# Values of a differential self-attention: computed once per tile and set out by transfers, instead of computed four times and masked

## The diff under test

Each tile's values are now one product of 128 rows by 256 columns, copied to a plain buffer `vsb` (by VectorE for tile 0, by ScalarE for tile 1). Sixteen transfers per tile, each of 32 partitions by four pieces of 16 numbers, carry the parts that belong to each head into `vblk`, which GpSimd has zeroed once. The replicated activations, the mask and the masking are gone. `dpv` waits for the transfers; so do the writers of buffers that share memory with `vsb` (`lat` for the first tile's, `ownT` for both). The transfers of tile 0 stand in SyncE's queue before the loads of `w12T`, those of tile 1 after them. All four orders are other lists than before.

```diff
-        x_rep = view(sc, 0, BT, 4, Q)
+        vsb = [view(lat, 0, 2 * D), view(qblk, 4 * P, 2 * D)]
...
-        on = view(vblk, 0, 2, P)
+        on = view(kblk, 0, 2, P)
...
+            def spread_values(t):
+                sp.wait_ge(consts_ready, 1)
+                if t:
+                    wait_filled(sp, ("dpv", t - 1))
+                wait_copied(sp, ("vd", t))
+                for b in range(BT):
+                    for j in range(4):
+                        m, h = divmod(j, 2)
+                        load(vblk[Q * j:Q * j + Q, b].rearrange("p (m g h) d -> p m g h d", m=2, g=G)[:, m, :, h, :],
+                             vsb[t][Q * b:Q * b + Q].rearrange("p (m g h d) -> p m g h d", m=2, g=G, h=2)[:, m, :, h, :], vblk_loaded)
...
             for i, (what, e) in enumerate(raw):
+                if what == "w12T" and e == 0:
+                    spread_values(0)
...
+            spread_values(1)
...
+                nc.gpsimd.memset(vblk[:], 0.0)
...
             def xT_(k, t):
                 key = ("xT", k, t)
-                src = bank(key)[:, 0:P]
-                if k != 1:
-                    copy_job(key, xT[:, P * t:P * t + P], src)
-                    return
-                wait_filled(act, key)
-                step(nc.scalar.activation(xT[:, P * t:P * t + P], src, ACT.Copy))
-
-                copied(nc.scalar.activation(x_rep, broadcast(src.rearrange("p (b q) -> p b q", q=Q), 2, 4), ACT.Copy), key)
+                copy_job(key, xT[:, P * t:P * t + P], bank(key)[:, 0:P])
...
+            def dval(t):
+                if t:
+                    wait_filled(act, ("scores0", B - 1, G - 1))
+                copy_job(("vd", t), vsb[t], bank(("vd", t))[:, 0:2 * P])
+
             def ownT_(t):
+                act.wait_ge(vblk_loaded, 16 * 4 * BT * NT)
...
-            def dval(t):
-                for i in range(2):
-                    key = ("vd", t, i)
-                    wait_filled(dve, key)
-                    copied(nc.vector.tensor_tensor(vblk[:, 2 * i:2 * i + 2], bank(key).rearrange("p (b n d) -> p b n d", b=2, d=16),
-                                                   broadcast(broadcast(maskv[:], 1, 2), 3, 16), ALU.mult), key)
...
             def lat_(t):
...
+                dve.wait_ge(vblk_loaded, 16 * 4 * BT)
...
             def dval(t):
-                for i in range(2):
-                    key = ("vd", t, i)
-                    wait_bank_free(pe, key)
-                    for m in range(2):
-
-                        ins = mm(bank(key)[:, T * m:T * m + T], x_rep[:, 2 * i + m].rearrange("p j q -> p (j q)"), ws[:, 2, :])
-                    filled(ins, key)
+                key = ("vd", t)
+                wait_bank_free(pe, key)
+                filled(mm(bank(key)[:, 0:2 * P], xT[:, P * t:P * t + P], ws[:, 2, :]), key)
...
             def dpv(t):
                 wait_copied(pe, ("daT", t))
-                wait_copied(pe, ("vd", t, 1))
+                pe.wait_ge(vblk_loaded, 16 * 4 * BT * (t + 1))
```

More of the change, by code:

```diff
@@ L43 @@
 PE_ORDER = """
[L44 to L73, removed]
@@ L74 @@
-hid1.0.7 y1.0.5 linout.1 y1.0.6 y1.0.7 xT.6.1 b1.0 hid1.1.0 hid1.1.1 hid1.1.2 gate1.1 y1.1.0 hid1.1.3 y1.1.1
-hid1.1.4 y1.1.2 hid1.1.5 y1.1.3 hid1.1.6 y1.1.4 y1.1.5 hid1.1.7 y1.1.6 cwT1.1 y1.1.7 b1.1
+start prep.0.0 prep.0.1 prep.0.2 prep.1.0 scores0.0.0 weight.w2T.0 prep.1.1 prep.1.2 prep.2.0 scores0.0.1
+scores0.0.2 scores0.0.3 scores0.1.0 scores0.1.1 scores0.1.2 bcast.0 scores0.1.3 bcast.1 prep.2.1 prep.2.2
+weight.w13T.0 p0T.0.0 weight.w13T.1 p0T.0.1 weight.w13T.2 weight.w13T.3 weight.w13T.4 p0T.0.2 weight.w13T.5 p0T.0.3
@@ new lines @@
+prep.3.0 weight.w13T.6 weight.w13T.7 p0T.1.0 av0.0.0 av0.0.1 av0.0.2 rows prep.3.1 prep.3.2 prep.4.0 p0T.1.1
+weight.w13T.8 p0T.1.2 prep.4.1 weight.wkT.0 prep.4.2 prep.5.0 p0T.1.3 weight.wkT.1 av0.0.3 av0.1.0 av0.1.1 av0.1.2
+scores0.2.0 scores0.2.1 scores0.2.2 scores0.2.3 scores0.3.0 scores0.3.1 scores0.3.2 scores0.3.3 prep.5.1
+weight.m12.0 p0T.2.0 p0T.2.1 prep.5.2 weight.w11T.0 p0T.2.2 prep.6.0 av0.1.3 av0.2.0 sums0.0 p0T.2.3 prep.6.1
+weight.w2T.1 p0T.3.0 p0T.3.1 p0T.3.2 p0T.3.3 prep.6.2 weight.w11T.1 weight.w11T.2 weight.w2T.2 av0.2.1 av0.2.2
@@ new lines @@
+av0.2.3 av0.3.0 scores0.4.0 scores0.4.1 scores0.4.2 scores0.4.3 scores0.5.0 scores0.5.1 scores0.5.2 scores0.5.3
+spread0.0 av0.3.1 av0.3.2 av0.3.3 p0T.4.0 p0T.4.1 p0T.4.2 prep.7.0 weight.w11T.3 out0.0 p0T.4.3 p0T.5.0 av0.4.0
+av0.4.1 av0.4.2 xT.1.0 scores0.6.0 scores0.6.1 scores0.6.2 scores0.6.3 dproj.0 dval.0 prep.7.1 prep.7.2 dscore.0
+p0T.5.1 lam_rows p0T.5.2 weight.woT.0 p0T.5.3 weight.w11T.4 weight.w11T.5 weight.w11T.6 weight.w11T.7 weight.g.0
+av0.4.3 av0.5.0 scores0.7.0 scores0.7.1 scores0.7.2 scores0.7.3 p0T.6.0 daT.0 p0T.6.1 av0.5.1 dpv.0 av0.5.2 av0.5.3
@@ new lines @@
+weight.w12T.0 p0T.6.2 weight.w12T.1 p0T.6.3 p0T.7.0 av0.6.0 av0.6.1 av0.6.2 sums0.1 doT.0 p0T.7.1 weight.w12T.2
+dout.0 av0.6.3 spread0.1 p0T.7.2 xT.2.0 p0T.7.3 gate0.0 hid0.0.0 weight.w12T.3 hid0.0.1 hid0.0.2 hid0.0.3 av0.7.0
+av0.7.1 av0.7.2 av0.7.3 cwT0.0 weight.w12T.4 hid0.0.4 y0.0.0 hid0.0.5 y0.0.1 hid0.0.6 y0.0.2 out0.1 y0.0.3 hid0.0.7
+weight.w12T.5 hid0.0.8 weight.w12T.6 weight.w12T.7 y0.0.4 y0.0.5 xT.1.1 dproj.1 y0.0.6 y0.0.7 xnT.0 y0.0.8 dval.1
+dscore.1 lat.0 xnT.1 q1.0.0 q1.0.1 qkp.0.0 qkp.0.1 scores1.0.0 ownT.0 scores1.0.1 ownS.0 scores1.0.2 scores1.0.3
@@ new lines @@
+scores1.1.0 xnT.2 scores1.1.1 daT.1 xnT.3 scores1.1.2 scores1.1.3 p1T.0.4 dpv.1 scores1.2.0 scores1.2.1 p1T.0.0
+p1T.0.1 p1T.0.2 p1T.0.3 av1.0.0 av1.0.1 av1.0.2 doT.1 scores1.2.2 dout.1 p1T.1.4 av1.0.3 scores1.2.3 p1T.1.0 p1T.1.1
+scores1.3.0 xT.2.1 p1T.1.2 p1T.1.3 hid0.1.0 gate0.1 scores1.3.1 hid0.1.1 scores1.3.2 av1.1.0 p1T.2.4 scores1.3.3
+cwT0.1 hid0.1.2 hid0.1.3 hid0.1.4 av1.1.1 y0.1.0 y0.1.1 hid0.1.5 p1T.2.0 hid0.1.6 y0.1.2 p1T.2.1 av1.1.2 av1.1.3
+hid0.1.7 y0.1.3 p1T.2.2 hid0.1.8 y0.1.4 p1T.2.3 y0.1.5 av1.2.0 p1T.3.4 av1.2.1 y0.1.6 xnT.4 av1.2.2 p1T.3.0 xnT.5
@@ new lines @@
+y0.1.7 av1.2.3 y0.1.8 p1T.3.1 own.0 p1T.3.2 p1T.3.3 av1.3.0 av1.3.1 av1.3.2 lat.1 av1.3.3 q1.1.0 q1.1.1 qkp.1.0
+qkp.1.1 oT1.0.0 oT1.0.1 ownT.1 scores1.4.0 ownS.1 scores1.4.1 xnT.6 scores1.4.2 scores1.4.3 out1.0 scores1.5.0
+scores1.5.1 p1T.4.4 scores1.5.2 xnT.7 scores1.5.3 scores1.6.0 p1T.4.0 p1T.4.1 xT.5.0 p1T.4.2 p1T.4.3 av1.4.0 av1.4.1
+lin.0 p1T.5.4 scores1.6.1 scores1.6.2 p1T.5.0 scores1.6.3 linout.0 av1.4.2 av1.4.3 p1T.5.1 p1T.5.2 xT.6.0 av1.5.0
+scores1.7.0 scores1.7.1 p1T.5.3 gate1.0 scores1.7.2 scores1.7.3 av1.5.1 av1.5.2 p1T.6.4 av1.5.3 p1T.6.0 p1T.6.1
@@ L76 @@
+hid1.0.0 av1.6.0 av1.6.1 p1T.6.2 y1.0.0 p1T.6.3 p1T.7.4 hid1.0.1 av1.6.2 p1T.7.0 p1T.7.1 av1.6.3 p1T.7.2 y1.0.1
+own.1 p1T.7.3 hid1.0.2 av1.7.0 av1.7.1 av1.7.2 av1.7.3 y1.0.2 oT1.1.0 oT1.1.1 hid1.0.3 out1.1 hid1.0.4 hid1.0.5
+y1.0.3 xT.5.1 y1.0.4 lin.1 hid1.0.6 y1.0.5 hid1.0.7 linout.1 y1.0.6 cwT1.0 y1.0.7 xT.6.1 b1.0 hid1.1.0 hid1.1.1
+gate1.1 hid1.1.2 y1.1.0 y1.1.1 hid1.1.3 hid1.1.4 y1.1.2 hid1.1.5 y1.1.3 hid1.1.6 y1.1.4 y1.1.5 hid1.1.7 cwT1.1
+y1.1.6 y1.1.7 b1.1
 """
 ACT_ORDER = """
-loads start prep.0.0 prep.0.1 prep.1.0 scores0.0.0 scores0.0.1 prep.0.2 prep.1.2 scores0.0.2 scores0.0.3 bcast.0
@@ L79 @@
[L79 to L97, removed]
+loads start prep.0.0 prep.0.1 prep.1.0 scores0.0.0 prep.0.2 prep.1.2 prep.2.0 scores0.0.1 scores0.0.2 scores0.0.3
@@ new lines @@
+scores0.1.0 scores0.1.1 scores0.1.2 scores0.1.3 bcast.1 prep.2.1 prep.2.2 weight.w13T.0 weight.w13T.1 p0T.0.1
+weight.w13T.3 weight.w13T.7 prep.3.0 weight.w13T.6 weight.w13T.5 prep.3.1 rows prep.3.2 prep.4.0 p0T.1.1 prep.4.1
+p0T.1.2 lam_dots prep.5.0 weight.wkT.1 prep.4.2 p0T.1.3 scores0.2.0 scores0.2.1 scores0.2.2 scores0.2.3 scores0.3.0
+scores0.3.1 scores0.3.2 scores0.3.3 prep.6.0 sums0.0 weight.w11T.0 weight.w11T.1 weight.w11T.2 prep.6.2 scores0.4.0
+scores0.4.1 scores0.4.2 scores0.4.3 scores0.5.0 scores0.5.1 scores0.5.2 scores0.5.3 p0T.4.1 p0T.4.2 weight.w11T.3
@@ new lines @@
+prep.7.0 p0T.5.0 xT.1.0 scores0.6.0 scores0.6.1 scores0.6.2 scores0.6.3 dproj.0 prep.7.2 p0T.5.2 p0T.5.1 dsoft.0.0
+dsoft.0.1 weight.w11T.4 p0T.5.3 weight.w11T.5 weight.w11T.6 weight.w11T.7 scores0.7.0 scores0.7.1 scores0.7.2 dpv.0
+p0T.6.0 scores0.7.3 weight.w12T.0 p0T.6.3 doT.0 weight.w12T.2 sums0.1 xT.2.0 gate0.0 hid0.0.0 hid0.0.1 weight.w12T.3
+act0.0.0 hid0.0.2 act0.0.1 p0T.7.3 hid0.0.3 cwT0.0 act0.0.2 hid0.0.4 act0.0.3 hid0.0.5 hid0.0.6 act0.0.4 act0.0.5
+hid0.0.7 act0.0.6 weight.w12T.6 hid0.0.8 weight.w12T.5 act0.0.7 xT.1.1 dproj.1 act0.0.8 weight.w12T.7 xnT.0 dval.1
@@ new lines @@
+lat.0 q1.0.0 dsoft.1.0 q1.0.1 xnT.1 qk.0.1 dsoft.1.1 qk.0.3 ownT.0 ownS.0 scores1.0.0 scores1.0.1 scores1.0.2
+scores1.0.3 xnT.2 daT.1 scores1.1.0 scores1.1.1 scores1.1.2 dpv.1 scores1.1.3 p1T.0.2 scores1.2.0 scores1.2.1 doT.1
+scores1.2.2 scores1.2.3 xT.2.1 yT.0 p1T.1.0 p1T.1.3 gate0.1 p1T.1.2 hid0.1.0 hid0.1.1 scores1.3.0 scores1.3.1
+act0.1.0 cwT0.1 hid0.1.2 scores1.3.2 hid0.1.3 hid0.1.4 act0.1.1 act0.1.2 hid0.1.5 act0.1.3 hid0.1.6 scores1.3.3
```

(37 more changed lines are left out.)

42 lines of the change are left out of this document (16 added, 26 removed).

## The computation

```python
def _L0_attn_ref(X, Wq, Wk, Wv, Wo, lambda_q1, ..., rms_scale):
    ...
    Q = (X @ Wq).reshape(B, N, H, 2 * Dh).transpose(0, 2, 1, 3)
    K = (X @ Wk).reshape(B, N, H, 2 * Dh).transpose(0, 2, 1, 3)
    V = (X @ Wv).reshape(B, N, H, 2 * Dh).transpose(0, 2, 1, 3)
    ...
    attn = softmax(A1) - lam * softmax(A2)
    O = jnp.einsum('bhqk,bhkd->bhqd', attn, V)
    O = O / sqrt(mean(O * O) + EPS) * rms_scale * (1.0 - LAMBDA_INIT)
    return O.transpose(0, 2, 1, 3).reshape(B, N, H * 2 * Dh) @ Wo
```

## Baseline

| | |
|---|---|
| device time, three runs | 282.82 us median (280.38 to 283.04) |
| profiled execution | 283.35 us, span 281.3 us |
| TensorE (PE) busy | 257.1 us, 91% |
| VectorE (DVE) busy | 217.0 us, 77% |
| ScalarE (ACT) busy | 131.8 us, 47% |
| GpSimd (POOL) busy | 101.0 us, 36% |
| granted TensorE clock, mean | 0.97 |
| chain that ended last | PE 50%, DVE 24%, SyncE's queue 9%, issue 7%, POOL 4%, DMA 3%, ACT 2% |

### Its profile

The page is one execution under the profiler, slowest core; times in us unless marked ns, Lnnn a source line. Parts: engine busy times, 40 slices in busy tenths (PEclk is TensorE's granted clock), DMA queues, the critical chain, the costliest instruction groups (busy, mean ns, idle before and its releaser), DMA issues.

```text
span 281.3 us, 6000 instructions
## 1 busy us (share of the span) xinstructions
PE 257.1 (91%) x2051; PEld 190.2 (68%) x2051; DVE 217.0 (77%) x633; ACT 131.8 (47%) x344; POOL 101.0 (36%) x180
## 2 busy tenths in 40 slices
...
DMA packets 16629, 14.18 MB, mean 50 GB/s; under 512 B 2422, under 2 KB 14168, under 8 KB 16472
## 3 DMA queue, kind: packets, MB, share of 16 engines
...
## 4 chain that ended last, share of the span: by engine, by line
PE 50%; DVE 24%; SPq 9%; issue 7%; POOL 4%; DMA 3%; ACT 2%; DVEq 0%; ACTq 0%; POOLq 0%
PE banks L1394 41%; PE banks L1399 9%; SPq L484 9%; DMA wraw<-in_L_ffn_w 3%; DVE big L1086 2%; DVE nmax L1068 2%; DVE pT L938 2%; DVE x_sb L1297 1%; DVE tmp L1308 1%; DVE hid L1366 1%; POOL small L578 1%; DVE sc L1244 1%; POOL big L659 1%; DVE small L1240 1%; POOL rstd L578 1%
## 5 line engine op out<-in xcount | busy, mean ns | idle before, releaser
L1399 PE MATMUL banks<-ident,big 128*128 128x128 f32 x256 | 36.3, 276 | 0.2
L1399 PEld LDWEIGHTS banks<-ident,big 128*128 128x128 f32 x256 | 29.8, 143 | 8.0 <-issue 6.5
L578 POOL TENSOR_TENSOR rstd<-rstd,minus_half 128x1 f32<-128x1 f32 (+2 forms) x19 | 14.5, 762 | 55.4 <-DVE rstd L952 45.7
L712 ACT ACTIVATE pT<-banks 128x512 f32<-128x512 f32 (+2 forms) x42 | 23.0, 549 | 19.0 <-PE banks L1399 12.2
L1394 PE MATMUL banks<-pT,ctx_sb 128*128 128x512 f32 x64 | 31.8, 593 | 0.0
L776 ACT ACTIVATE big<-big,nmax 128x544 f32<-128x544 f32 x32 | 23.8, 743 | 15.6 <-DVE nmax L1086 12.5
L776 ACT ACTIVATE big<-banks,nmax 128x512 f32<-128x512 f32 x32 | 21.6, 691 | 10.5 <-DVE nmax L1068 8.9
L1086 DVE CUSTOM_DVE_ANT_0 big<-banks,negmask,nlat 128x512 f32<-128x512 f32 x32 | 23.1, 744 | 3.2 <-PE banks L1394 2.5
L938 DVE COPY pT<-banks 128x512 f32<-128x512 f32 (+1 forms) x32 | 19.9, 632 | 6.2 <-PE banks L1399 6.2
L659 POOL TENSOR_SCALAR big<-big,rinv 128x512 f32<-128x512 f32 x32 | 21.7, 699 | 0.0
L1068 DVE TENSOR_REDUCE nmax<-banks 128x1 f32<-128x512 f32 x32 | 19.9, 680 | 2.3 <-PE banks L1394 2.1
(11 more groups left out here) (275 smaller groups left out, 551.2 us busy)
## 6 DMA issues: line engine op xcount, KB each, us to landing
...
```

Source lines behind the costliest of these rows:

```text
L578: return nc.gpsimd.tensor_tensor(dst, src, minus_half[:, 0:src.shape[1]], ALU.pow)
L712: copied(nc.scalar.activation(dst, src, ACT.Copy), key)
L1399: return nc.tensor.transpose(dst, src, ident[0:k, 0:k])
```

## Timing with the edit

Run time went up by 1.8%.

The kernel became slower: 287.88 us (285.20 to 288.99, 10 runs) against 283.09 us for the kernel before in the same comparison, a ratio of 1.0185 (95% interval 1.014 to 1.023). The forecast was 279.3 us, with a range of 275 to 285 us. The profiled execution took 286.68 us, its span is 284.8 us.

The account below looks back on a forecast made before the run. It took a serial chain of small steps, VectorE and TensorE taking turns in one stretch per tile, to set the pace. Savings of 1.6, 1.3 and 0.6 us, together 3.5, gave 282.8 − 3.5 = 279.3 us, range 275 to 285.

Parts of the forecast that it names:

- the new orders may give or take a microsecond or two: All engines' lists: reordering shifts the time by a microsecond or two either way; nothing in the rows says which.
- work saved on TensorE counted in full as time saved: First tile, value matmuls directly ahead of the score matmuls, on the chain: TensorE's 1.6 us less work is 1.6 us saved.
- smaller value products: Both tiles, TensorE: about 1.6 and 1.4 us less work; first tile's saves 1.6 us, second's counts for little.
- VectorE's masking: Second tile, between normalised latents and softmax: removing 1.28 us of VectorE saves 1.3 us, as ScalarE does the replacing copy.
- a shorter wait on ScalarE: Before the second tile's projections: without ScalarE's replicating copy, an estimated 0.6 us of TensorE's 1.26 us wait is saved.
- The transfers: Sixteen per tile take 11.2 us, from about 75 to 86 and 124 to 135 us, before readers at 91.6 and 139.4.
- The forecast way to a slower kernel: 64-byte pieces: 1.2 us per transfer, 3.0 landing, 22 us; both readers wait, about 292 us; slower by over 1%: 0.14.

## Afterwards

### Why the prediction was wrong

**The main cause.** The changed kernel's new list for GpSimd puts the first tile's layer norm ahead of the normalisation of contexts 1 to 3 and part of 4. GpSimd idles 33.4 us in front of it and then does that work just when the self-attention needs it: the reciprocal root, ready to start at 89.4 us, starts at 93.1. TensorE runs dry for 3.2 us, and its clock falls behind that to 0.73, 0.50 and 0.91 of full in the three windows of 4 us from 96 us on. Of the loss against the kernel before, the clock is the larger part. With 24 useless transposes put into the stall, the wait ended at the same moment (96.55 us), the clock behind it stayed at 1.00, and the kernel took 283.3 us instead of 287.9; its ratio to the kernel before fell from 1.0185 to 1.005, some 70% of the loss. With the layer norm moved back in GpSimd's list, one word, wait and clock both went: the awaited transposes came 5.2 us earlier, and the kernel took 278.7 us. The list alone isn't enough for the loss: the old program under the same new lists took 282.5 us, as much as before.

**The step that failed: "the new orders may give or take a microsecond or two".** The term for the lists was mis-sized. They were treated as noise around the program's gain; one place in one of them was worth 9.2 us to the changed program, and 3.2 us to the old one. The two lists of GpSimd show the place, and the profile before has the idle time that the new one uses up: GpSimd waited 26.9 us for the same root there, as it had done its other work earlier. That the new list moves this work up against the root could have been read before the run; how much it would cost could not.

**A second step that failed: work saved on TensorE counted in full as time saved.** The forecast took 3.5 us off for the smaller value products, for VectorE's masking and for a shorter wait on ScalarE. The value product did shrink, from 2.20 to 0.60 us in the first tile, as forecast. But the next pace was GpSimd's. With the old program under the new lists TensorE stood still 1.82 us at this place, the clock held behind it, and the time was 282.5 us, no different from before; with the changed program the stall was 3.2 us, and the clock fell. Having less to do only brought TensorE to the wait sooner: in an execution of the changed program without an early fall of the clock (the one in which 24 useless transposes ran behind the stall) it got there 1.0 us earlier than the old program (at 91.5 instead of 92.5 us), while GpSimd's root started 0.4 us later (91.5 instead of 91.1 us). Under the same lists the changed program took 289.9 us against 283.4 for the old one (the lists of before), 287.9 against 282.5 (the new lists), and 278.7 against 279.3 (the new lists with GpSimd in time). So the forecast gain showed in no set of lists; only in the last could the program be ahead at all, and the interval of the 278.7 us (ratio 0.975 to 1.003) neither shows nor excludes 3.5 us. In the second tile, the wait of 1.26 us for ScalarE's copy went as forecast, but 0.93 us of other waits stood in its place (0.41 and 0.52 us, the second for VectorE); no run measures what the masking, 1.28 us of VectorE, gave back.

**The step left out: the granted clock.** The sum took every duration at the clock of its row. Before, the clock's mean was 0.970; after, 0.958. As an estimate from these means, that is 12.0 us of full clock forgone (0.042 × 284.8) against 8.4 (0.030 × 281.3), 3.5 us more, while the saved value products are worth 2.5 us in the rows (4.09 us before, 1.62 after). TensorE's busy time didn't fall at all (257.1 us before, 257.5 after).

**The transfers: half right.** In the first tile, sixteen in a row took 11.5 us to issue plus 1.8 to land, 13.3 us where 11.2 were forecast. They were in by about 86 us as forecast, ahead of their reader at 87.2, but by luck: they started 2 us earlier than forecast and took 2 us longer. In the second they started at 129.3 us instead of 124, since the values were copied late, and ended at 141.4; the copy of ownT (into the buffer that shares memory with the values) waited 3.0 us for them. That miss was the smaller one: with three quarters of the transfers left out the kernel still took 285.5 us, some 2 us less, and with the second tile's values taken earlier, so that this wait was gone, 290.4. The Trainium skill, DMA: Bandwidth & Descriptors, in its section on the anatomy of one DMA, gives one transfer a fixed part of about 2 us, most of it for completion, fitted to transfers issued from GpSimd. The landing time here, of transfers issued from SyncE, is near it: 1.8 us. The forecast way to a slower kernel, transfers of 1.2 us each, did not come: the median was 0.60 us. With the lists of before, though, the changed program took 289.9 us, and there TensorE waited 2.4 us for a weight load queued behind the transfers and 2.8 us for ownT; these costs are real where the lists leave no slack.

**What stays open.** The clock also falls at 20 us in the profiled execution of the changed kernel (0.65 from 20 to 24 us) and in those of its variants under the new lists, but not in the one in which 24 useless transposes ran behind the stall. The work up to there is the same in all of these; without that fall the same TensorE instruction came 1.5 us earlier (47.1 instead of 48.6 us), and no run explains it. Nor does any run show why the clock fell behind the stall of 3.2 us with the changed program and held behind the one of 1.8 us with the old.
